# Graph layer: the two products that lay out an edge window, moved into two row tiles of TensorE

### What does this kernel compute?

```python
h = relu(layernorm(x))
summed = segment_sum(h[src], dst)            # first edge stage, 206250 edges
deg = segment_sum(ones, dst)
x = x + concat([h, summed / max(deg, 1)]) @ W + b
h = relu(layernorm(x))
zmax = max(h, axis=-1)
q = 0.95 * zmax[src] * e1 + e0               # e: [206250, 2, 64], second edge stage
z = 0.2 * h + 0.8 * segment_sum(q, dst) / (segment_sum(e1, dst) + 1e-6)
x = x + where(deg > 0, z, h)
```

### Which lines change?

The four rows of chunks 0, 1 and 2 are put at partitions 20 to 31, those of chunks 3 and 4 at partitions 32 to 39. The one contraction over 128 partitions becomes two over 32: partitions 32 to 63 for chunks 3 and 4 (2 x 129 = 258 columns), partitions 0 to 31 for chunks 0 to 2 (3 x 129 = 387 columns). The key column of a chunk moves from the end of the table to behind the chunk's 128 columns, and chunks stand 172 columns apart in PSUM, so that the two products write two banks. The two constant rows of the table are now needed in each block of 32 partitions, and are made for all partitions at once and added to the table.

```diff
+WR32 = 32
+WA = WR32 - 12
+WC = 172
...
-            spread=sb("spread", [P, WV * (P + 1)], FP16),
+            spread=sb("spread", [P, WV, P + 1], FP16),
...
-                nc.gpsimd.iota(row_i[:], [[-4, WV]], base=0, channel_multiplier=1).then_inc(iotas, 1)
+                nc.gpsimd.iota(row_i[:], [[-4, WV]], base=-WA, channel_multiplier=1).then_inc(iotas, 1)
...
-                v.wait_ge(table_steps, 7)
+                v.wait_ge(iotas, 4)
+                nc.vector.tensor_scalar(in_rows[:], p_i[:], WR32 - 1, None, ALU.bitwise_and).then_inc(table_steps, 1)
+                v.wait_ge(table_steps, 8)
+                nc.vector.tensor_scalar(is_const[:, 0:1], in_rows[:], 8.0, -1.0, ALU.is_equal, ALU.mult).then_inc(table_steps, 1)
+                nc.vector.tensor_scalar(is_const[:, 1:2], in_rows[:], 9.0, -1.0, ALU.is_equal, ALU.mult).then_inc(table_steps, 1)
+                nc.vector.tensor_scalar(is_const[:, 2:3], in_rows[:], 9.0, None, ALU.is_equal).then_inc(table_steps, 1)
+                v.wait_ge(table_steps, 11)
+                nc.vector.tensor_scalar(const_part[:], m_sq[:], is_const[:, 1:2], is_const[:, 2:3], ALU.mult, ALU.add).then_inc(table_steps, 1)
+                v.wait_ge(table_steps, 12)
+                nc.vector.scalar_tensor_tensor(out=const_part[:], in0=m_part[:], scalar=is_const[:, 0:1], in1=const_part[:], op0=ALU.mult, op1=ALU.add).then_inc(table_steps, 1)
+                v.wait_ge(table_steps, 13)
                 v.wait_ge(table_made, 1 + WV)
-
-                for at, part, add in ((32, m_part, 0.0), (64, m_sq, 1.0)):
-                    nc.vector.tensor_scalar(m["spread"][at:at + 1, 0:WE].rearrange("o (j m) -> o j m", m=P), part[at:at + 1, :].unsqueeze(1).to_broadcast([1, WV, P]),
-                                            -1.0, add, ALU.mult, ALU.add).then_inc(table_made, 1)
+                nc.vector.tensor_tensor(m["spread"][:, :, 0:P], m["spread"][:, :, 0:P], const_part[:].unsqueeze(1).to_broadcast([P, WV, P]), ALU.add).then_inc(table_made, 1)
...
+        chunks_sq = ps_square[:, 0:WV * WC].rearrange("p (j c) -> p j c", c=WC)
...
-                        sp.dma_start(rows[0:4 * WV, k, :], staggered(starts[k])).then_inc(rows_in[k], 16)
+                        sp.dma_start(rows[WA:WA + 4 * WV, k, :], staggered(starts[k])).then_inc(rows_in[k], 16)
...
-                        nc.vector.tensor_copy(keys[:, i % 2, :], ps_square[:, WE:WE + WV]).then_inc(keys_out, 1)
+                        nc.vector.tensor_copy(keys[:, i % 2, :], chunks_sq[:, :, P]).then_inc(keys_out, 1)
...
-                    nc.tensor.matmul(ps_square[:, 0:512], rows[:, k, 0:P], m["spread"][:, 0:512], start=True, stop=True)
-                    nc.tensor.matmul(ps_square[:, 512:WE + WV], rows[:, k, 0:P], m["spread"][:, 512:WE + WV], start=True, stop=True).then_inc(squared, 1)
+                    for at, first, end in ((WR32, 3, WV), (0, 0, 3)):
+                        last = nc.tensor.matmul(chunks_sq[:, first:end, 0:P + 1], rows[at:at + WR32, k, 0:P], m["spread"][at:at + WR32, first:end, :], start=True, stop=True)
+                    last.then_inc(squared, 1)
...
-                    nc.scalar.activation(hot_src[:, i % OS, :, :], ps_square[:, 0:WE].rearrange("p (j c) -> p j c", c=P), ACT.Relu).then_inc(src_hot, 1)
+                    nc.scalar.activation(hot_src[:, i % OS, :, :], chunks_sq[:, :, 0:P], ACT.Relu).then_inc(src_hot, 1)
```

More of the change, by code:

```diff
@@ L59 @@
 PIECES = [(j, b, max(lo, b * WB), min(hi, (b + 1) * WB)) for j, (lo, hi) in enumerate(SPANS) for b in range(2) if lo < (b + 1) * WB and hi > b * WB]
+assert 3 * WC > 512 >= 2 * WC + P + 1 and WV * WC <= 1024 and 4 * 3 + WA == WR32
 assert WS == WT and len(SPANS) == WV and 2 * KS < 2048 and KM * WD == 32
@@ L179, in prepare @@
         row_i = sb("row_i", [P, WV], I32)
+        in_rows, is_const, const_part = sb("in_rows", [P, 1], I32), sb("is_const", [P, 3]), sb("const_part", [P, P])
         is_low, is_hi, is_lo = (sb(k, [P, WV]) for k in ("is_low", "is_hi", "is_lo"))
@@ L307, in _ @@
                 nc.vector.tensor_scalar(is_lo[:], row_i[:], 2.0, None, ALU.is_equal).then_inc(table_steps, 1)
-                nc.vector.tensor_scalar(m["spread"][:, WE:WE + WV], row_i[:], 3.0, None, ALU.is_equal).then_inc(table_made, 1)
+                nc.vector.tensor_scalar(m["spread"][:, :, P], row_i[:], 3.0, None, ALU.is_equal).then_inc(table_made, 1)
                 v.wait_ge(iotas, 2)
@@ L316, in _ @@
                 for j in range(WV):
-                    nc.vector.tensor_scalar(m["spread"][:, j * P:(j + 1) * P], m_i[:], is_low[:, j:j + 1], is_hi[:, j:j + 1], ALU.mult, ALU.subtract).then_inc(table_made, 1)
-                v.wait_ge(table_steps, 7)
+                    nc.vector.tensor_scalar(m["spread"][:, j, 0:P], m_i[:], is_low[:, j:j + 1], is_hi[:, j:j + 1], ALU.mult, ALU.subtract).then_inc(table_made, 1)
+                v.wait_ge(iotas, 4)
[9 more added lines that the diff above has]
+                v.wait_ge(table_steps, 13)
                 v.wait_ge(table_made, 1 + WV)
-                for at, part, add in ((32, m_part, 0.0), (64, m_sq, 1.0)):
-                    nc.vector.tensor_scalar(m["spread"][at:at + 1, 0:WE].rearrange("o (j m) -> o j m", m=P), part[at:at + 1, :].unsqueeze(1).to_broadcast([1, WV, P]),
-                                            -1.0, add, ALU.mult, ALU.add).then_inc(table_made, 1)
+                nc.vector.tensor_tensor(m["spread"][:, :, 0:P], m["spread"][:, :, 0:P], const_part[:].unsqueeze(1).to_broadcast([P, WV, P]), ALU.add).then_inc(table_made, 1)
                 v.wait_ge(iotas, 3)
```

### What does the profiler show before the change?

The page is one execution under the profiler, slowest core; times in us unless marked ns, Lnnn a source line. Parts: engine busy times, 40 slices in busy tenths (PEclk is TensorE's granted clock), DMA queues, the critical chain, the costliest instruction groups (busy, mean ns, idle before and its releaser), DMA issues. The chain is left out here.

```text
span 1152.3 us, 43892 instructions
## 1 busy us (share of the span) xinstructions
PE 1018.3 (88%) x14477; PEld 780.5 (68%) x14477; DVE 853.9 (74%) x3055; ACT 824.8 (72%) x1229; POOL 507.7 (44%) x652
## 2 busy tenths in 40 slices
PE   0227999999999999999999666999999999999994
PEld 0115777777777777777777564777777777777774
DVE  7977888888888888888888675555555555555557
ACT  2647888888888888888888544666666666666653
POOL 3155776666666666666660246212212112121123
PEclk9998999999999999999999977999999999999998
DMA  7414221212221212122110007888888888888822
GB/s 169 130 39 77 47 46 41 43 39 43 41 43 41 43 40 42 41 43 41 41 40 7 2 1 226 258 269 265 270 264 265 270 265 270 264 265 271 264 71 56
DMA packets 149584, 142.72 MB, mean 124 GB/s; under 512 B 29300, under 2 KB 140713, under 8 KB 149447
## 3 DMA queue, kind: packets, MB, share of 16 engines
q1 hardware_dynamic: 135206, 118.74, 34.1%
q0 software_dynamic: 12560, 21.10, 8.8%
q10 hardware_dynamic: 1781, 2.43, 1.0%
HBM read 134.44 MB, written 7.78 MB: 123 GB/s over the span
## 5 line engine op out<-in xcount | busy, mean ns | idle before, releaser
L765 POOL DMA_INDIRECT g_rows<-h_dram,g_src x360 | 344.2, 956 | 167.8 <-issue 109.7
L808 DVE TENSOR_SCALAR hot_key<-iota,w_keys 128x294 bf16<-128x294 f16 (+4 forms) x1600 | 408.5, 323 | 11.2
L871 PE MATMUL ps_counts<-hot_key,hot_src 128*128 128x294 bf16 (+3 forms) x2240 | 299.6, 273 | 3.0 <-issue 2.1
L935 ACT CAST counts<-ps_counts 128x784 f16<-128x784 f32 x320 | 261.2, 816 | 35.5 <-PE ps_counts L871 34.6
L924 ACT ACTIVATE hot_src<-ps_wsq 128x640 bf16<-128x640 f32 x320 | 226.1, 707 | 55.5 <-DVE w_keys L804 33.3
L1097 ACT ACTIVATE sums<-ps_square,low_bias 128x1024 f16<-128x1024 f32 x202 | 225.0, 1114 | 56.2 <-PE ps_square L1048 56.2
L846 PE MATMUL ps_sums<-h,counts 128*128 128x194 bf16 x1960 | 254.0, 247 | 0.6 <-ACT parts L912 0.6
L871 PEld LDWEIGHTS ps_counts<-hot_key,hot_src 128*128 128x128 bf16 x2240 | 192.6, 98 | 51.7 <-issue 14.6
L1192 POOL TENSOR_TENSOR sums<-sums,zsrc 128x128 f32<-128x128 f32 x202 | 82.0, 406 | 316.1 <-DVE zsrc L1134 316.1
L846 PEld LDWEIGHTS ps_sums<-h,counts 128*128 128x128 f16 x1960 | 165.7, 97 | 39.6 <-ACT counts L935 0.8
L1056 PEld LDWEIGHTS ps_z<-zpart,sums 128*128 128x128 f16 x4848 | 154.3, 96 | 49.4 <-issue 2.4
(11 more groups left out here) (235 smaller groups left out, 843.2 us busy)
## 6 DMA issues: line engine op xcount, KB each, us to landing
et<-in_edge_attr_2x_dram SPq DMA_DIRECT2D x202, 512.0 KB, 4.5
g_rows<-h_dram,g_src POOLq DMA_INDIRECT x360
w_rows<-rows_dram SPq DMA_DIRECT2D x320, 10.0 KB
square<-lows_dram SPq DMA_DIRECT2D x202, 10.0 KB
h_dram<-h POOLq DMA_DIRECT2D x7, 339.5 KB, 7.3
lows_dram<-lows SPq DMA_DIRECT2D x5, 402.8 KB
rows_dram<-rows SPq DMA_DIRECT2D x4, 402.8 KB
out_dram<-tmp SPq DMA_DIRECT2D x3, 512.0 KB
```

The source lines that it names most:

```text
L765: pool.indirect_dma_start(g_rows[:, q % 2, c, :], None, m["h3_dram"], bass.IndirectOffsetOnAxis(g_src[:, q, c:c + 1].bitcast(U32), 0)).the ...
L808: last = nc.vector.tensor_scalar(hot_key[:, i % OS, AT[j]:AT[j + 1]], iota[:, lo * T:hi * T], float(i % KM * KS), keys[:, i % 2, j:j + 1], ...
L871: last = nc.tensor.matmul(ps_counts[i % BS][:, b, (lo - b * WB) * T:(hi - b * WB) * T], hot_src[:, i % OS, j, :], hot_key[:, i % OS, at:at ...
L935: nc.scalar.copy(counts[:, half, :, i * WD:(i + 1) * WD].rearrange("p c (b d) -> p c b d", b=2), ps_counts[i % BS][:, :, 0:WB * T].rearran ...
```

### How long did it take before?

| | |
|---|---|
| time, median of 3 runs | 1156.29 us (1154.74 to 1163.92) |
| the profiled execution, its own time | 1154.39 us |
| its span | 1152.3 us |
| PE, DVE, ACT, POOL busy | 88%, 74%, 72%, 44% of the span |
| mean granted TensorE clock | 0.976 |
| first edge stage | from about 60 us to 640 us of the span |
| square products L839 (512 columns) and L840 (133 columns) | 320 of each |

### What happened to the run time?

Run time went up by 1.8%.

The time rose from 1156.79 us (median of 4 runs, 1154.74 to 1163.92) to 1180.37 us (median of 4, 1170.53 to 1182.17). The ratio is 1.0175, with a 95% interval of 1.0103 to 1.0248: slower, by 1 to 2.5%. Each set mixes runs at two granted clocks; with the clock alike the change costs 15.3 us, or 1.3%.

A forecast was written before the change was run, and what follows sets the result against it. TensorE was taken to bound the kernel where the change acts; 1156.3 us less 22 us for the square products plus 1 us of preparation gave about 1135 us, range 1121 to 1152 us.

The forecast's parts named there:

- TensorE sets the pace: First edge stage, 300 to 450 us: TensorE busy 147.25 of 150 us, VectorE 129.21, ScalarE 128.58; a window every 1.80 us.
- The pair costs 0.16 to 0.21 us instead of 0.27: Two square products per window: streaming together saves 0.05 to 0.10 us, 16 to 32 us over 320 windows, taken as 22.
- The second tile's weight load stands exposed, 0.05 us: Between the two square products: the load waits for the first matmul's start, so the pair costs 0.21 us, not 0.16.
- The way to a slower kernel, 1173 us: Square products: tiles take turns, exposed weight loads at both size changes add 0.05 us per window, 16 us; over 1% slower: 0.05.
- The way to an unchanged time: Square products: tiles take turns without extra gap, 645 columns stream as before, 1157 us; chance of within 1%: 0.25.
- windows that wait for the other engines return less of a saving: First edge stage: windows waiting for VectorE or ScalarE return less, so 22 us was taken from 16 to 32.
- The preparation, 1 us more: Preparation ahead of the windows: the larger table costs VectorE about 1 us more.

The follow-up runs named there:

- the larger set: The change run again unaltered against the kernel before: 1171.34 us (median of 12) against 1163.68 us (median of 17), ratio 1.0100 (1.0064 to 1.0137).

### Why was the prediction wrong?

The forecast was 1135 us, 1121 to 1152 us, faster by over 1%. Measured were 1180.37 us at first and 1171.34 us in the larger set. In what follows the pair is the two square products of a window, and the step across the pair goes from the start of the product ahead of it to the start of the product behind it.

**The main cause.** TensorE pays for each change between products on the whole array and products in a row tile: 94 ns into it and 92 ns out of it, measured in a kernel that ran the two square products one after the other in a single tile of 32 rows and differed in little else from one that ran them on the full array. The change switches twice in each of 320 windows. It gives back 109 ns, because the two products now start 3 ns apart instead of following each other. Where TensorE does not wait for another engine, the step across the pair so went from 359 ns to 450 ns. With the same layout and table but without row tiles the kernel took 1157.1 us, 1.2 us over the kernel before at like clock: the cost hangs on the tiles. The Trainium skill says, in "TensorEngine Tiling (Array Packing)", under "Tiling Modes", that "Changing tiling mode (not just tile) drains the TensorE"; the runs agree, and put about 0.09 us on each change, for tiles of 32 and of 64 rows alike (559 and 560 ns for the whole step).

**TensorE sets the pace: right for five windows in eight.** Where it does, a window with a gathered group's sums went from about 1.80 to 1.90 us and one without from 1.64 to 1.74 us: 91 ns across the pair, and about 10 ns at the products behind it, where one step of 83 ns became 94. For the other three in eight see below.

**The pair costs 0.16 to 0.21 us instead of 0.27, which saves 0.05 to 0.10 us per window and 22 us in all: the step that failed.** Side by side the two products do run. But the sum counted only the columns of the pair, 387 instead of 645, and a weight load between them, and took for granted that the products ahead and behind overlap with a row tile's as they do with a full-array one. In the trace before, a weight load starts 2 ns after the start of the matmul ahead of it; into the row tile it starts 175 ns after it, where one such product follows another after 86 ns. The saving of 0.10 us was right in size; the term of two switches, 0.19 us, was missing, and turned it into a loss of 0.09 us.

**The second tile's weight load stands exposed, 0.05 us: wrong.** Both loads are done in 0.09 us together and the second matmul starts 3 ns after the first. The load of another row tile does not wait for the first tile's matmul.

**The way to a slower kernel, 1173 us, came near the measured time by chance.** It let the tiles take turns, which they do not, and it put 0.05 us on both switches together, where they cost 0.19 us. The way to an unchanged time, tiles that take turns with no gap, falls by the same 3 ns.

**Why 15 us and not 29.** 91 ns in each of 320 windows would be 29 us. But there is one PSUM tile for the pairs, and in the kernel before TensorE already waited ahead of many of them until ScalarE's Relu had read it: of the 288 windows between the first 16 and the last 16, 107 had a pair that started more than 100 ns after the product ahead, where 86 ns is the step without a wait, 93 of them in the same three windows of each tile of eight. Relu was late in one of them because VectorE made the one-hot rows of the gathered tile, 0.49 us, ahead of the keys, in another because ScalarE first copied a gathered group's sums, 0.31 us. The weight load ahead of the pair, idle for Relu, in these two windows before:

```profile
467.54 0.10 PEld L839 LDWEIGHTS ps_wsq<-spread,w_rows 128*128 128x128 f16 x1 [0.39 <-ACT hot_src L924]
479.71 0.10 PEld L839 LDWEIGHTS ps_wsq<-spread,w_rows 128*128 128x128 f16 x1 [0.31 <-ACT hot_src L924]
```

and in a second trace of the change, the window that answers to the second line:

```profile
490.51 0.09 PEld L853 LDWEIGHTS ps_wsq<-spread,w_rows 32*128 32x128 f16 x2 [0.21 <-ACT hot_src L938]
```

In the 181 windows without such a wait the step across the pair grew from 363 to 453 ns in the mean in that second trace, 16.2 us together. In the 107 it shrank from 626 to 568 ns, which gives 6.2 us back. There the array is empty when the pair comes, so entering the row tile adds nothing, and what is left is that the two products run side by side: with both in one tile of 32, one after the other, the same 107 steps were not shorter but 7 ns longer. That is 10.0 of the 13.0 us that the 288 windows took longer; 2.7 us more lie between the products with `h3`. The whole stage, from the first square product to the last product with `h3`, grew by 14.2 us, and by 15.5 us in the second trace. With the clock alike, whole runs differ by 15.3 us (1155.8 to 1171.1 us, medians of 16 and 11). The forecast held that windows that wait for the other engines return less of a saving; the change was a loss, and they took less of that.

**The other 8 us of the first median are not the change.** Three of its first four runs had the lower mean clock (0.965 to 0.967), one of the four before took 1163.92 us. Both kernels have both sorts of runs, about 10 us apart.

**The preparation, 1 us more: right in size.** The first square product came at 78.6 us instead of 78.0, and the stage with the new layout but no tiles took 577.0 us instead of 575.4.

A price of this size could have been read before. In the second edge stage of the kernel before, column tiles of 32 columns (L1065) stand between full-array products. Their rounds of four start 0.109 us apart, and the full-array product behind the last one starts 0.205 us after it (medians; 198 places): 0.10 us more, at a change of tile size. One such place, the sixteen products of the tiles, the full-array product behind them, and its weight load:

```profile
890.79 0.65 PE L1065 MATMUL ps_acc<-et,sums 128*32 128x128 f32 x16
891.37 0.60 PE L1048 MATMUL ps_square<-square,low_spread 128*128 128x512 f16 x2
891.36 0.11 PEld L1048 LDWEIGHTS ps_square<-square,low_spread 128*128 128x128 f16 x2 [0.20 <-ACT sums L1097]
```

ScalarE's instruction, which the last line names, had ended 0.24 us before that load started (median of the 198 places), so it is not what the load waited for.

### What carries over to other kernels?

Count tile-size changes, not only columns. A pair of small products put into row tiles between full-array products pays two switches, here 0.19 us and about 0.01 us more behind them; it wins if running side by side saves more than that (here it hid 258 columns, 0.11 us, and a loss of 0.10 us per window was left; an estimate at that rate is that about 500 hidden columns would break even), or if the array stands idle ahead of it anyway, as in the 107 windows above, where the pair in two tiles saved 58 ns. Many such products behind one switch should win too; no run here shows it. Look in the trace for the start of the weight load: where it no longer starts beside the matmul ahead and no other engine is waited for, the overlap is lost, though the engine's busy share stays the same (147.25 and 147.71 of 150 us here). And when a kernel's runs fall into two sorts by their mean granted clock, compare like with like before the rest is explained.

### What did the runs show of the hardware?

- A weight load for another row tile and that tile's matmul run fully beside the first tile's: two loads within 0.09 us, two matmuls 3 ns apart, the longer (387 columns) setting the end.
- In the kernel before, full-array weight loads start 2 ns after the start of the full-array matmul ahead of them, so they overlap with it. The Trainium skill says, in "TensorE: Matmul & The Clock Gate", in Part 3, "Packing small matmuls — row/col tiling", that a load overlaps with matmuls in flight only when the row group differs, though its account of the mechanism there also lets a load go ahead into the background weight buffer. Against the first of these the measurement differs, and it decides: what stops the overlap is a change of tile size. In one tile of 32 the second load starts 11 ns after the first matmul, and the products follow each other at 122 ns for 258 columns, against 110 ns on the full array.
- In the 80 us behind the stage, unchanged code ran at a mean clock of 0.62 of full speed in one trace of the change and 0.77 in the other (0.79 in the kernel before), between the levels of 2.4 and 1.2 GHz; from the stage to the last matmul the two traces of the same kernel took 492.8 and 484.0 us. TensorE had idled for about 12.65 us before its first matmul there in all three. What decides between the two was not tried.
